# Field layout and load pattern of the replicated rows in a DLRM interaction tower

### What does this kernel compute?

```python
e = stack([tbl_f[ids[:, f]] for f in range(39)], axis=1)      # (1024, 39, 16)
h = e
for W, b in ((W0, b0), (W1, b1), (W2, b2)):                    # 128 output rows each
    z = einsum('bfd,bgd->bfgd', e, h)                          # h: 39 fields, then 64 rows
    cur = relu(einsum('bfgd,fgl->bld', z, W.reshape(39, Fk, 128)) + b[None, :, None])
    # of layers 0 and 1, rows 0..63 are the next h, rows 64..127 go out; of layer 2 all go out
z = concatenate(outs, axis=1).sum(-1)                          # (1024, 256)
h = relu(concatenate([z, dense_ctx], 1) @ W_top1 + b_top1)     # 512
h = relu(h @ W_top2 + b_top2)                                  # 256
y = h @ W_top3
```

### What was edited?

Before, quadrant k (32 partitions) of `x_quad` held a run of ten consecutive fields, one per tile, each copied to 32 partitions. Each quadrant is loaded by its own DMA per group of tiles, whose packets cover two to four rows (4 to 8 KB); with one extra DMA for the field that closes quadrant 1 a chunk takes 17 DMAs. After, a tile holds sixteen consecutive fields (16 t to 16 t + 15, modulo 39), each copied to eight partitions, and one DMA of 2 KB per partition fills all 128 partitions of it; the last tile takes two, so that a chunk takes 11. Weights are laid out on the host for the new order. Bytes, tiles, products and matmuls are the same in number and shape.

```diff
--- before.py
+++ after.py
@@ -61,10 +61,18 @@
 FIRST_CHUNKS = 1
 SHIFT_ENDS = (2, 4, 6, T0)
 QUAD_ENDS = (2, 4, 6, TX)
+G = 8
+GROUPS = P // G
 SELF_LOADS = SPT + 1
 SHIFT_LOADS = (SPT + 1, SPT, SPT, 2)
-QUAD_LOADS = (QUADS, QUADS, QUADS, QUADS + 1)
-QUAD_FIELDS = [list(range(0, 10)), list(range(10, 19)) + [9], list(range(19, 29)), list(range(29, 39))]
+QUAD_LOADS = (2, 2, 2, TX - 6 + 1)
+LAST_QUADS = (0, 0, 1, 2)
+
+
+def quad_field(t, p):
+
+    block = QUADS * t + (p // R if t < TX - 1 else LAST_QUADS[p // R])
+    return (R // G * block + p % R // G) % F
 
 
 def layer_jobs(layer, jobs=None):
@@ -330,15 +338,14 @@
                                  x_rows(SELF0 - NEAR, [[1, SPARE], [2 * NEAR, 2], [1, 1]], c)).then_inc(x_shift_in[g], 16)
 
             def load_quad(c, q, g):
-                t, end = spans(QUAD_ENDS)[g]
-                for k in range(QUADS):
-                    rows, fields = slice(k * R, (k + 1) * R), QUAD_FIELDS[k][t:end]
-                    n = len(fields) if fields[-1] > fields[0] else len(fields) - 1
-                    sp.dma_start(x_quad[q % 2][rows, t:t + n].rearrange("p t n -> p (t n)"),
-                                 x_rows(fields[0], [[0, R], [1, n]], c)).then_inc(x_quad_in[q % 2][g], 16)
-                    if n < len(fields):
-                        sp.dma_start(x_quad[q % 2][rows, end - 1], x_rows(fields[-1], [[0, R], [1, 1]], c)
-                                     ).then_inc(x_quad_in[q % 2][g], 16)
+                for t in range(*spans(QUAD_ENDS)[g]):
+                    to = x_quad[q % 2][:, t, :]
+                    if t < TX - 1:
+                        parts = [(to, GROUPS, quad_field(t, 0))]
+                    else:
+                        parts = [(to[R:P], GROUPS - R // G, quad_field(t, R)), (to[0:R], R // G, quad_field(t, 0))]
+                    for rows, n, field in parts:
+                        sp.dma_start(rows, x_rows(field, [[1, n], [0, G], [1, 1]], c)).then_inc(x_quad_in[q % 2][g], 16)
 
             def load_top():
 
@@ -906,13 +913,14 @@
 
 
     def by_quads(w):
-        w = w.reshape(F, H // R, R, L)
-        out = np.zeros((2, QUADS, TX, R, L), w.dtype)
-        for turned in range(2):
-            for k, fields in enumerate(QUAD_FIELDS):
-                out[turned, k] = w[fields, (k + turned) % 2]
-        out[0, 0:2, TX - 1] = 0
-        return out.transpose(1, 3, 0, 2, 4).reshape(P, T1, L)
+        w = w.reshape(F, H, L)
+        out = np.zeros((P, 2, TX, L), w.dtype)
+        for p in range(P):
+            for turned in range(2):
+                for t in range(TX):
+                    if t < TX - 1 or turned or p >= LEFT:
+                        out[p, turned, t] = w[quad_field(t, p), (p // R + turned) % 2 * R + p % R]
+        return out.reshape(P, T1, L)
 
     tables = [np.asarray(inputs[f"tbl_{f}"]) for f in range(F)]
     ids = np.asarray(inputs["ids"])
```

### What did one profiled run look like?

How to read it: one execution, slowest core, us unless ns; L and a number is a source line. 1 busy time by engine, 2 the same in 40 slices (tenths; PEclk the granted TensorE clock), 3 DMA queues, 4 the chain that set the end, 5 groups by cost and what they waited for, 6 DMA issues and landing times.

```text
span 1202.0 us, 18241 instructions
## 1 busy us (share of the span) xinstructions
PE 1165.1 (97%) x4070; PEld 748.6 (62%) x4070; DVE 1135.9 (94%) x1049; ACT 844.2 (70%) x1026; POOL 995.6 (83%) x643
## 2 busy tenths in 40 slices
PE   0899999999999999999999999999999999999999
PEld 0456666666666666666666666666666666666664
DVE  3699999999999999999999999999999999999962
ACT  2477767777776777777677777767687776768754
POOL 7888888888888888888888888888888888876650
PEclk9999999999999999999999999999999999999999
DMA  6887455566556556645556764565566555565100
GB/s 190 175 185 182 117 132 130 124 155 155 124 119 137 123 127 155 155 121 116 141 121 131 156 151 116 118 143 119 137 153 149 118 115 143 122 141 150 49 1 1
DMA packets 127055, 156.23 MB, mean 130 GB/s; under 512 B 84849, under 2 KB 90609, under 8 KB 123666
## 3 DMA queue, kind: packets, MB, share of 16 engines
q1 hardware_dynamic: 113794, 152.84, 53.0%
q0 software_dynamic: 10240, 2.64, 2.4%
q10 hardware_dynamic: 2960, 0.18, 0.2%
HBM read 151.69 MB, written 3.87 MB: 129 GB/s over the span
## 4 chain that ended last, share of the span: by engine, by line
PE 94%; DMA 2%; POOL 1%; issue 1%; ACT 1%; DVE 0%; SPq 0%; ACTq 0%; DVEq 0%; POOLq 0%
PE ps_layer L737 87%; PE ps_layer L766 3%; PE ps_layer L764 3%; POOL emb L423 1%; PE self_ps L784 1%; DMA x_rows<-emb 1%; DMA x_shift<-x_rows 1%; PE h_straight L784 1%; PE h_turned L784 1%; PE ps_layer L784 1%; POOL z_lo L446 0%; ACT h_turned L519 0%; DVE z_nat L639 0%; SPq L326 0%; DMA emb<-table,rows_all 0%
## 5 line engine op out<-in xcount | busy, mean ns | idle before, releaser
L446 POOL TENSOR_TENSOR z_lo<-z_pool,z_hi 128x1024 fp32r<-128x1024 f32 x288 | 685.3, 2398 | 72.9 <-ACT z_hi L501 69.7
L737 PE MATMUL ps_layer<-z_hi,w_hi 128*128 128x512 f32 x958 | 469.4, 490 | 0.0
L737 PE MATMUL ps_layer<-z_nat,w_all 128*128 128x512 f32 x906 | 430.2, 598 | 31.4 <-DVE z_nat L639 31.4
L737 PE MATMUL ps_layer<-z_hi,w_lo 128*128 128x512 f32 x958 | 379.3, 396 | 0.0
L423 POOL DMA_INDIRECT emb<-table,rows_now x290 | 276.0, 952 | 90.1 <-issue 55.8
L501 ACT ACTIVATE z_hi<-z_pool 128x1024 fp32r<-128x1024 f32 x288 | 303.7, 1054 | 52.7 <-DVE z_pool L639 40.5
L501 ACT ACTIVATE z_hi<-z_ps 128x1024 fp32r<-128x1024 f32 x191 | 196.1, 1027 | 205.6 <-DVE z_ps L639 200.3
L737 PE MATMUL ps_layer<-z_lo,w_hi 128*128 128x512 f32 x958 | 302.8, 397 | 3.3 <-POOL z_lo L446 2.3
L737 PEld LDWEIGHTS ps_layer<-z_nat,w_all 128*128 128x128 f32 x906 | 172.8, 191 | 164.7 <-issue 140.5
L639 DVE TENSOR_TENSOR z_nat<-x_quad,h_straight 128x1024 f32<-128x1024 f32 x192 | 233.1, 1214 | 14.4 <-ACT h_straight L512 12.2
L737 PEld LDWEIGHTS ps_layer<-z_hi,w_hi 128*128 128x128 f32 x958 | 181.0, 189 | 87.8 <-issue 52.8
(11 more groups left out here) (89 smaller groups left out, 431.1 us busy)
## 6 DMA issues: line engine op xcount, KB each, us to landing
x_quad<-x_rows SPq DMA_DIRECT2D x384, 128.0 KB, 2.7
x_shift<-x_rows SPq DMA_DIRECT2D x288, 156.0 KB
x_quad<-x_rows SPq DMA_DIRECT2D x96, 256.0 KB
x_self<-x_rows SPq DMA_DIRECT2D x96, 78.0 KB
x_quad<-x_rows SPq DMA_DIRECT2D x32, 192.0 KB
emb<-table,rows_now POOLq DMA_INDIRECT x290
x_rows<-emb SPq DMA_DIRECT2D x153, 20.0 KB
w_all<-w SPq DMA_DIRECT2D x2, 1280.0 KB, 9.6
```

The source lines that it names most:

```text
L446: nc.gpsimd.tensor_tensor(part(z_lo, job, c, q), z_of(job, c, q), part(z_hi, job, c, q).bitcast(F32), ALU.subtract).then_inc(lo_made[PSPLI ...
L737: return nc.tensor.matmul(ps[bank][:], w[0:rows, at + t, :], v[0:rows, t, :], start=opens and first and j is jobs[0] and t == 0, stop=clos ...
```

### What were the times without the change?

| | |
|---|---|
| time, median of 3 runs | 1203.86 us (1203.72 to 1204.99) |
| the profiled execution | 1203.77 us, its span 1202.0 us |
| TensorE matmul busy | 1165.1 us, 97% |
| VectorE busy | 1135.9 us, 94% |
| ScalarE busy | 844.2 us, 70% |
| GpSimd busy | 995.6 us, 83% |
| the queue of the loads | 113794 packets, 152.84 MB, 53.0% of 16 DMA engines |
| the chain of work that ended last | PE 94%, DMA 2%, POOL 1%, issue 1%, ACT 1% |

### What was expected?

The prediction took TensorE and VectorE together to bound the steady state, where the change gives 0 us, and took a 0.6 us gain at the start: 1203.9 - 0.6 = 1203.3 us, range 1199.8 to 1207.0.

### Faster or slower?

The edit hardly moved the run time (-0.26%).

| | before | after |
|---|---|---|
| time, median of 8 runs | 1204.05 us (1202.82 to 1204.99) | 1201.38 us (1200.38 to 1201.75) |
| ratio, 95% interval | | 0.9974 [0.9966, 0.9983] |
| the profiled execution: its time, its span | 1203.77, 1202.0 us | 1201.41, 1199.6 us |
| matmul busy of TensorE | 1165.1 us | 1163.6 us |
| idle time of the matmul queue from 39 to 1150 us | 5.9 us | 3.8 us |

The account below looks back on a forecast made before the run.

Parts of the forecast that it names:

- Nothing to gain or lose in the steady state: In 30 of the 32 chunks, fewer issues and twice as many packets of half the size cannot reach the end: 0 us.
- What can move is the start: From 27 to 40 us, chunk 0's quads, 2.6 MB or about 12 us, stand ahead of chunk 1's stores.
- Transfers to all partitions, with each row read 8 times and not 32, may be faster: Loads of chunk 0's quads: wider DMAs might move 10% more per second.
- 10% more per second: Chunk 0's quads would end 1.2 us sooner, about 1 us of TensorE's 2.9 us idle goes; gain taken as 0.6 us.
- its 212 GB/s: Rate the prediction read for the full DMA engines from 27 to 40 us, before the change.
- The full share of 1.04: DMA share from 27 to 40 us, from which the prediction called the engines full at the start.
- TensorE's 2.9 us: TensorE idle at the start, told after x_shift of chunk 1 released VectorE; about 1 us of it was to go.
- the other 3.0 us: TensorE's further idle time at the start, in three short waits.
- At most 5.9 us can be had: All TensorE idle time at the start, 2.9 us and 3.0 us, taken as the most to be had.
- Small packets might cost 25% of the rate: Strongest way to slower: 2 KB packets, chunk 0's quads end 3 to 4 us later, 1207.5 us; slower by over 0.2%: 0.18.
- the case called likeliest: Whole kernel: time within 0.2%, chance 0.58, against 0.24 for faster and 0.18 for slower by over 0.2%.

### Why was the prediction right in range and in the part of the run, and wrong in size and in the wait?

**The cause of the measured outcome.** A transfer that writes all 128 partitions moves the replicated rows faster than transfers that write 32 partitions each: 272 against 218 GB/s while the DMA engines are full in both. The kernel feels this once, in the first 70 us. There the loads of `x_quad` for chunk 0 (the quads) keep the DMA engines busy while the store of chunk 1's rows waits for them on a queue of its own, filled by ScalarE: from 40 to 42 us the store moved 142 packets before the change and 828 after. The store landed 2.7 us sooner (x_self of chunk 1 was issued at 45.25 and not 47.99 us), x_shift of chunk 1 no longer kept VectorE waiting for 1.7 + 0.4 us, and TensorE lost 2.1 us less in short waits for VectorE and GpSimd. The median fell from 1204.05 to 1201.38 us. With only chunk 0 loaded the new way the kernel took 1201.22 us; with only chunk 0 loaded the old way it took 1204.26 us, a ratio of 1.0000 [0.9991, 1.0009] to the kernel before.

**Why width is the cause.** All four kernels with 128-partition loads of chunk 0 moved 253 GB/s or more from 33 to 37 us and took 1201.2 to 1201.7 us. The kernels with 32-partition loads moved 196 to 230 GB/s and took 1203.1 to 1204.6 us. How often a row is read did not matter: with one row for all 128 partitions the wide form took 1201.45 us, and with each row read only twice the narrow form took 1204.16 us. Nor did the packets: the wide form with 4 KB took 1201.65 us and the narrow form with 2 KB 1204.55 us. Fewer and larger narrow transfers (13 a chunk, up to 256 KB) moved 215 GB/s and took 1204.42 us. The Trainium skill, in "SBUF — State Buffer", section "Door 1: The DMA port swizzle", states that partitions 0 to 31 reach 8 of the 16 ports, with a ceiling of about 218 GB/s, and 0 to 127 reach all 16. The trace agrees with these two levels: the narrow load of the kernel before ran at 218 GB/s, all queues counted, and the wide one at 272. The section "Can I just issue two DMAs to hit both halves?" of that page gives only 6% for two transfers to different halves; with the quadrants in the order 0, 2, 1, 3 the rate from 33 to 37 us rose by 5.5%, to 230 GB/s. From 37 to 40 us it was 259 GB/s against 223, which is more than that 6%. The time had a ratio of 0.9991 [0.9982, 1.0000], which alone would not show a gain. The ports themselves are seen in no trace here, so they stay an explanation. What is shown is that 128 partitions in one transfer are faster than 32; widths between them were not run.

**Step by step.**

- *Nothing to gain or lose in the steady state, since TensorE and VectorE bind there and the loads run nearly a chunk ahead.* Right. From 120 to 600 us TensorE is busy 480.00 of 480 us in both kernels, and 31 of 32 chunks loaded the new way gave nothing beyond the noise (1204.26 us).
- *What can move is the start, where the quads of chunk 0 delay the stores and x_shift of chunk 1.* Right: 1201.22 us with the new load in chunk 0 alone, 1204.26 us with the old load there alone. The stores delayed are ScalarE's, on a queue of their own; they share the DMA engines with the quads and do not stand behind them in one queue.
- *Transfers to all partitions, with each row read 8 times and not 32, may be faster.* Half right. The width counts; how often a row is read does not (276 GB/s with one row for all partitions, 272 with sixteen).
- *10% more per second, so that the quads end 1.2 us sooner, and 0.6 us gained in all.* This term was too small. From 27 to 40 us, where the prediction read its 212 GB/s, the changed kernel moved 252, 19% more, and from 33 to 37 us 25% more (272 / 218). From the first issue of the quads to x_self of chunk 1 it took 17.5 us and not 21.1, 3.7 us less by the unrounded times, and the gain was 2.67 us, more than four times the forecast. The 10% was a guess with no row behind it. The full share of 1.04 did not bound it either, since the changed kernel shows the same share at the higher rate.
- *The idle time to win from is TensorE's 2.9 us, behind VectorE's wait for x_shift.* Wrong wait. That one ended at 40.68 us, at TensorE's first matmul of layer 1 of chunk 0, and was for ScalarE's h and VectorE's product of it; it is 2.9 us after the change too. VectorE's wait for x_shift ended at 59.79 us. It reached TensorE through the short waits that the prediction counted as the other 3.0 us, and these fell to 0.9 us. A view of waits from 39 to 1150 us lists waits side by side that lie 20 us and more apart; the time of each had to be looked up before a chain was made of them.
- *At most 5.9 us can be had.* True as a bound, and not tight: 2.9 us of it belonged to another cause.
- *Small packets might cost 25% of the rate and the kernel take 1207.5 us.* Did not come true. Half the packet size in the narrow form moved 211 GB/s against 218, and 1204.55 us has a ratio of 1.0002 [0.9993, 1.0011]. The changed kernel itself has packets of 2 KB.
- The time lay in the range (1199.8 to 1207.0 us), whose lower end allowed for more than the forecast gain. But the case called likeliest, a change within 0.2%, was not what happened: the median is 0.26% lower, with an interval of 0.17% to 0.34%. With the rate too low and the wait the wrong one, the range held partly by luck.

**Why no more came.** After the change DMA is out of the chain that ended last. By that chain the start is set by GpSimd, which gathers the first chunks until 44.38 us before it makes its first z_lo. Landing still sooner brought nothing: in the kernel that changed only chunk 0's quads these moved at 303 GB/s and x_self of chunk 1 was issued at 44.05 us, 1.2 us sooner than in the changed kernel, and the time was the same within the noise, 1201.22 us.

### What carries over to other kernels?

Load over all 128 partitions in one transfer when rows are replicated, and lay the data out so that this is possible; four transfers that each fill a quadrant ran at four fifths of the rate here. Expect it to pay only where the load is waited for: here in 1 chunk of 32, and even there through a store of another queue that shared the DMA engines with it, and the load that waited for the store. Before idle time is assigned to a wait, look up when each of its pieces ends.

### What did the runs show of the hardware that was not expected?

- The busy share of the DMA engines does not tell a slow load from a fast one. From 33 to 37 us it read 1.04 at 218 GB/s and 1.06 at 272 GB/s.
- Reading one row of 2 KB from all 128 partitions costs no rate: 276 GB/s, against 272 with sixteen rows.
- The time to issue a transfer was longer with 128 partitions than with 32. SyncE took 6.38 us for 14 transfers to 32 partitions (0.46 us each), 7.44 us for 11 to 128 partitions (0.68 us), and 9.46 us for 11 of those reading one row (0.86 us). Sixteen rows read twice by 32 partitions took 8.94 us for 14 (0.64 us, against 0.46 us with one row), so the shape of the source goes with it as well, though not in one direction. The size does not: 5 transfers of two tiles to 128 partitions took 3.23 us (0.65 us each). Nor are these constants: the same 14 narrow transfers took 7.23 us for chunk 1. Six fewer transfers per chunk thus saved SyncE almost nothing in chunk 0: 17 took from 26.86 to 34.70 us, 11 from 27.79 to 35.23 us.
- Rows given as separate 2 KB runs that touch in memory became larger packets: 107650 in all, against 113794 before. With every second row they stayed at 2 KB, 137346 packets in place of 113794.
